# A sparse-attention threshold search: scores computed once per row tile and kept in SBUF, the mask on GpSimd, the front's work buffers apart

**Profiler page.** How to read it: one execution, slowest core, us unless ns; L and a number is a source line. 1 busy time by engine, 2 the same in 40 slices (tenths; PEclk the granted TensorE clock), 3 DMA queues, 4 the chain that set the end, 5 groups by cost and what they waited for, 6 DMA issues and landing times. The chain is left out here.

```text
span 2364.1 us, 27232 instructions
## 1 busy us (share of the span) xinstructions
PE 1754.3 (74%) x8288; PEld 826.3 (35%) x8288; DVE 1877.4 (79%) x4281; ACT 1222.6 (52%) x2609; POOL 115.8 (5%) x146
## 2 busy tenths in 40 slices
PE   2564774878778787878778787878778786767658
PEld 1121121122642246222642256223643255215327
DVE  1535799799887988799887989899987988598662
ACT  1240773467625674467625673467625673466222
POOL 0001000100010000100010000100000000000000
PEclk8695885888879897897878898988877887768779
DMA  5424114010652036110552046100642022202103
GB/s 105 79 50 72 18 33 75 13 20 1 150 111 28 1 106 136 28 20 1 150 111 28 1 110 149 22 9 9 171 77 28 1 72 92 27 1 90 60 0 95
DMA packets 145924, 138.77 MB, mean 59 GB/s; under 512 B 13207, under 2 KB 129255, under 8 KB 145767
## 3 DMA queue, kind: packets, MB, share of 16 engines
q1 hardware_dynamic: 145774, 136.99, 27.0%
HBM read 115.39 MB, written 21.04 MB: 58 GB/s over the span
## 5 line engine op out<-in xcount | busy, mean ns | idle before, releaser
L1296 DVE TENSOR_REDUCE mx<-PS 128x1 f32<-128x512 f32 x512 | 337.3, 682 | 109.8 <-PE PS L763 107.7
L858 PE MATMUL PS<-back_arena 96*128 96x512 bf16 x768 | 318.5, 451 | 141.8 <-ACT back_arena L1137 94.9
L1137 ACT ACTIVATE back_arena<-PS,ntrial 128x512 bf16<-128x512 f32 x512 | 350.6, 696 | 95.3 <-PE PS L858 53.4
L1070 ACT ACTIVATE front_arena<-PS 128x512 f32<-128x512 f32 x512 | 290.9, 616 | 142.3 <-PE PS L775 139.1
L763 PE MATMUL PS<-front_arena 120*128 120x512 f16 x512 | 232.7, 467 | 84.6 <-DMA front_arena<-parts 57.2
L1157 ACT ACTIVATE back_arena<-PS 128x512 f32<-128x512 f32 x256 | 149.1, 597 | 274.6 <-PE PS L922 273.7
L1015 PE MATMUL PS<-xeT,w 128*128 128x128 f32 x1536 | 226.0, 301 | 30.0 <-DVE late_arena L1646 22.8
L775 PE MATMUL PS<-front_arena 121*128 121x512 f16 x512 | 206.7, 429 | 42.5 <-DVE mx L1296 25.2
L1545 DVE SCALAR_TENSOR_TENSOR back_arena<-PS,back_arena 128x512 f32<-128x512 f32 x256 | 167.6, 687 | 84.2 <-ACT back_arena L1157 83.5
L1015 PEld LDWEIGHTS PS<-xeT,w 128*128 128x128 f32 x1536 | 210.2, 212 | 53.6 <-DVE late_arena L1646 25.9
L858 PEld LDWEIGHTS PS<-back_arena 96*128 96x128 bf16 x768 | 75.7, 104 | 380.7 <-ACT back_arena L1137 204.0
(11 more groups left out here) (236 smaller groups left out, 2269.4 us busy)
## 6 DMA issues: line engine op xcount, KB each, us to landing
w<-in_L_ffn_w_kernel SPq DMA_DIRECT2D x128, 344.0 KB, 3.6
front_arena<-parts SPq DMA_DIRECT2D x48, 512.0 KB
wo<-in_L_ffn_wo_kernel SPq DMA_DIRECT2D x64, 320.0 KB, 4.1
parts<-front_arena SPq DMA_DIRECT2D x24, 768.0 KB, 5.3
back_arena<-parts SPq DMA_DIRECT2D x96, 128.0 KB, 6.3
front_arena<-parts SPq DMA_DIRECT2D x48, 128.0 KB
xin<-in_L_attn_x SPq DMA_DIRECT2D x8, 256.0 KB, 15.9
out<-xres SPq DMA_DIRECT2D x8, 256.0 KB, 3.6
```

The source lines that it names most:

```text
L858: return pe.matmul(bank(to), q1s[0:K1, h, qt * 128:(qt + 1) * 128], k1s[0:K1, h, :], start=True, stop=True)
L1070: act.activation(probs0[:, w % RING, :], bank(to[0]), ACT.Exp, scale=SCALE0).then_inc(prob0.sem, prob0.one())
L1137: act.activation(junk[:, n % 2, :], bank(4 + seen % 2), ACT.Sign, bias=ntrial[:, r, i:i + 1], accum_out=signs[:, r, i:i + 1]).then_inc(cou ...
L1296: dve.tensor_reduce(mx0[:, g:g + 1], bank(to[0]), AX.X, ALU.max).then_inc(tile_maxed.sem, tile_maxed.one())
```

**Starting point.**

| | before |
|---|---|
| time, median of three runs | 2356.55 us (2355.85 to 2359.36) |
| profiled execution | 2365.86 us, span 2364.1 us |
| granted TensorE clock, mean | 0.827 of full speed |
| TensorE busy | 1754.3 us, 74% |
| VectorE busy | 1877.4 us, 79% |
| ScalarE busy | 1222.6 us, 52% |
| GpSimd busy | 115.8 us, 5% |

**Task.**

```python
def _L1_attn_ref(x, Wq, bq, Wk, bk, Wv, bv, Wo, bo, Wd, bd, Wg, bg, Wgp, bgp):
    ...
    k = max(int(S * SPARSITY), 1)                      # 51 of 512 scores of a row
    Q, K, V = (heads(Wq, bq), heads(Wk, bk), heads(Wv, bv))
    scores = jnp.einsum('bhqd,bhkd->bhqk', Q, K) * scale
    thr = jax.lax.top_k(scores, k)[0][..., k - 1:k]
    masked = jnp.where(scores >= thr, scores, -jnp.inf)
    probs = jax.nn.softmax(masked, axis=-1)
    attn = jnp.einsum('bhqk,bhkd->bhqd', probs, V)
    ...

x = L0_attn_x                                          # (8, 512, 128) f32
x = x + _L0_attn_ref(_layernorm(x, axis=-1), ...)      # 16 heads, softmax over 512 keys
x = x + _L0_ffn_ref(_layernorm(x, axis=-1), ...)       # top-2 gate of a sequence, x + mix
x = x + _L1_attn_ref(_layernorm(x, axis=-1), ...)      # 8 heads, only the top 51 scores
x = x + _L1_ffn_ref(_layernorm(x, axis=-1), ...)       # 8 experts, top-2, capacity 128
return x
```

**Modification.** Each row tile's scores are computed once. ScalarE copies them from PSUM into one of eight slots in SBUF (`ranked`), counts against the first trial from PSUM, and later counts against the second trial from the slot. The trial is moved for groups of four row tiles instead of eight (`GRP`), and counting runs two groups ahead of ranking. The mask is made by two GpSimd instructions: the first writes -2^60 where a score lies above the second trial, the second adds the score; VectorE reads the result in one of three slots (`work`) instead of two. `below`, `junk` and `work` get SBUF of their own (`ranks`), and so do the work buffers of `proj` and `after` (`front_work`), which shared an arena with the stacked q and k of layer 0. In PSUM the maxima and scores of `attend` alternate between two banks instead of three, its weighted sums go to bank 2, `proj` and `after` use bank 3 alone, and the experts use banks 6 and 7 instead of 0 and 1. Expert weights have two slots instead of three, and the up and down weights are loaded apart. `ORDER` is another table for every engine. Left out of the diff below: that table, semaphores, and further lines that only change a bank's number.

```diff
+FAR = 2.0 ** 60
...
-GRP = TI // 4
+GRP = 4
...
-STREAM = 3
+STREAM = 2
...
     fills, filled = {"max": 1, "maxrow": 1, "score": 1 if maxima else 2, "norm": 1}, 0
     for n, step in enumerate(out):
         fill = fills.get(step[0], 0)
-        out[n] = (*step, [(filled + i) % 3 for i in range(fill)])
+        out[n] = (*step, [(filled + i) % (2 if maxima else 3) for i in range(fill)])
...
-    def counts(r, g):
-
-        return [("count", r, i) for i in range(g * GRP, (g + 1) * GRP)] + [("next", r, g)] * (r == 0)
-
-    out, rest = [("first", 0, 0)] + counts(0, 0), []
-    for r in range(2):
-        for g in range(1 - r, TI // GRP):
-            rest += counts(r, g)
-    per = -(-len(rest) // (TI // 2))
+    def counts(g):
+
+        return [("count", 0, i) for i in range(g * GRP, (g + 1) * GRP)] + [("next", 0, g)]
+
+    out, rest = [("first", 0, 0)] + counts(0) + counts(1), []
     for i in range(0, TI, 2):
+        if i % GRP == 0 and i + 2 * GRP < TI:
+            rest = counts(i // GRP + 2)
         out.append(("rank", 0, i))
-        out += rest[:per]
-        rest = rest[per:]
+        out += rest[:3]
+        rest = rest[3:]
     return out
...
         back_arena = sb("back_arena", [128, 15360])
+        ranks = sb("ranks", [128, 2304])
...
-        dense0 = front_arena[:, 8192:11264].bitcast(F16).rearrange("p (w i t) -> p w i t", w=2, t=S)
+        front_work = sb("front_work", [128, 3904])
+        dense0 = front_work[:, 0:3072].bitcast(F16).rearrange("p (w i t) -> p w i t", w=2, t=S)
         probs0 = front_arena[:, 8192:12288].rearrange("p (w t) -> p w t", w=RING)
...
-        dense1 = front_arena[:, 0:1536].bitcast(BF16).rearrange("p (w i t) -> p w i t", w=2, t=S)
-        full1 = front_arena[:, 1536:2560].rearrange("p (w t) -> p w t", w=2)
...
+        dense1 = front_work[:, 0:1536].bitcast(BF16).rearrange("p (w i t) -> p w i t", w=2, t=S)
+        full1 = front_work[:, 1536:2560].rearrange("p (w t) -> p w t", w=2)
...
-        below = back_arena[:, 4096:4608].rearrange("p (i w) -> p i w", w=WINDOW)
-        junk = back_arena[:, 4608:5120].bitcast(BF16).rearrange("p (w t) -> p w t", w=2)
-        work = back_arena[:, 5120:6144].rearrange("p (w t) -> p w t", w=2)
-        ranked = back_arena[:, 6144:8192].rearrange("p (w t) -> p w t", w=4)
+        below = ranks[:, 0:512].rearrange("p (i w) -> p i w", w=WINDOW)
+        junk = ranks[:, 512:768].bitcast(BF16)
+        work = ranks[:, 768:2304].rearrange("p (w t) -> p w t", w=3)
+        ranked = back_arena[:, 4096:8192].rearrange("p (w t) -> p w t", w=8)
...
+                if b:
+                    sp.wait_ge(score0.sem, score0.at(b, 0))
                 for dst, own, parts in ((k0s, 1, (0, 1, 0)), (q0s, 0, (0, 0, 1))):
-                    if own == 0:
-                        yield
-                        if b:
-                            sp.wait_ge(var_psum.sem, var_psum.at(b - 1, 1))
-                            sp.wait_ge(parts1_out.sem, parts1_out.at(b - 1, 16))
...
                     if n + STREAM < B * E1:
+                        sp.wait_ge(gate_up.sem, gate_up.at(b, 2 * e + 2))
+                        load_up(n + STREAM)
+                    yield
+                    if n + STREAM < B * E1:
                         sp.wait_ge(ye_psum.sem, ye_psum.at(b, e + 1))
-                        load_expert(n + STREAM)
+                        load_down(n + STREAM)
...
+                for what, r, i in steps_rank:
+                    if what == "rank":
+                        yield
+                        pool.wait_ge(trial_ready.sem, trial_ready.at(b, 2 + i // GRP))
+                        for j in (i, i + 1):
+                            pool.wait_ge(rank_copied.sem, rank_copied.at(b, j + 1))
+                            if j >= 3:
+                                pool.wait_ge(rank_done.sem, rank_done.at(b, j - 2))
+                            pool.tensor_scalar(work[:, j % 3, :], ranked[:, j % 8, :], trial[:, 1, j:j + 1], -FAR,
+                                               ALU.is_gt, ALU.mult).then_inc(beyond.sem, beyond.one())
+                        for j in (i, i + 1):
+                            pool.wait_ge(beyond.sem, beyond.at(b, j + 1))
+                            pool.tensor_tensor(work[:, j % 3, :], work[:, j % 3, :], ranked[:, j % 8, :], ALU.add
+                                               ).then_inc(rank_masked.sem, rank_masked.one())
...
-                    if i >= 2:
-                        pe.wait_ge(lo0.sem, lo0.at(b, i - 1))
-                    pe.matmul(bank(2 + i % 2), w, xnT[2][:], start=True, stop=True).then_inc(proj0.sem, proj0.one())
-                yield
-                pe.wait_ge(lo0.sem, lo0.at(b, len(ws) - 1))
-                by_tokens(2 + len(ws) % 2, xnT[2], wv0[:], proj0)
+                    if i >= 1:
+                        pe.wait_ge(lo0.sem, lo0.at(b, i))
+                    pe.matmul(bank(3), w, xnT[2][:], start=True, stop=True).then_inc(proj0.sem, proj0.one())
+                yield
+                pe.wait_ge(lo0.sem, lo0.at(b, len(ws)))
+                by_tokens(3, xnT[2], wv0[:], proj0)
...
                     pe.wait_ge(ones_rows.sem, 32)
-                if b >= 1:
-                    pe.wait_ge(var1_ready.sem, var1_ready.at(b - 1, 1))
-                if b >= 3:
-                    pe.wait_ge(out_ready.sem, out_ready.at(b - 3, 1))
+                if b:
+                    attended(b - 1)
...
-                            mm = pe.matmul(PS[32 * j:32 * j + 32, 3, :], vaug0[:, kt, 4 * g + j, :],
+                            mm = pe.matmul(PS[32 * j:32 * j + 32, 2, :], vaug0[:, kt, 4 * g + j, :],
...
-                turn(xn[0], xnT_psum[0], 2)
+                turn(xn[0], xnT_psum[0], 3)
                 yield
                 pe.wait_ge(xnT_ready[0].sem, xnT_ready[0].at(b, 2))
                 pe.matmul(bank(3), wk1[:], xnT[0][:], start=True, stop=True).then_inc(proj1.sem, proj1.one())
-                pe.matmul(bank(2), wq1[:], xnT[0][:], start=True, stop=True).then_inc(proj1.sem, proj1.one())
                 yield
                 pe.wait_ge(full1_ready.sem, full1_ready.at(b, 1))
+                pe.matmul(bank(3), wq1[:], xnT[0][:], start=True, stop=True).then_inc(proj1.sem, proj1.one())
+                yield
+                pe.wait_ge(full1_ready.sem, full1_ready.at(b, 2))
...
-                n, free = 0, {}
+                n, seen, free = 0, counted.per * b, {}
                 for what, r, i in steps_rank:
-                    yield
+                    seen += {"count": 1, "rank": 2}.get(what, 0)
                     if what == "count":
-                        if i % GRP == 0:
-                            pe.wait_ge(trial_ready.sem, trial_ready.at(b, 1 + r * (1 + i // GRP)))
+                        yield
                         if n % 2 in free:
-                            pe.wait_ge(free[n % 2][0].sem, free[n % 2][1])
+                            pe.wait_ge(counted.sem, free[n % 2])
                         score_rows(i, 4 + n % 2).then_inc(count_tile.sem, count_tile.one())
-                        free[n % 2] = (counted, count_tile.count)
+                        free[n % 2] = seen
                         n += 1
-                    elif what == "rank":
-                        for j in (i, i + 1):
-                            if n % 2 in free:
-                                pe.wait_ge(free[n % 2][0].sem, free[n % 2][1])
-                            score_rows(j, 4 + n % 2).then_inc(rank_tile.sem, rank_tile.one())
-                            free[n % 2] = (rank_copied, rank_tile.count)
-                            n += 1
...
                 if b:
-                    pe.wait_ge(combT_ready.sem, combT_ready.at(b, 0))
-                    pe.wait_ge(xeT_ready.sem, xeT_ready.at(b, 0))
+                    pe.wait_ge(out_ready.sem, out_ready.at(b, 0))
                 pe.wait_ge(edge_split.sem, edge_split.at(b, 3))
...
+                    pe.wait_ge(down_loaded[(E1 * b + e) % STREAM].sem, 32 * ((E1 * b + e) // STREAM + 1))
                     for c in range(FC):
                         n = 128 if c < FC - 1 else FL
-                        mm = pe.matmul(PS[:, 0, HALF:HALF + D], hid[0:n, e % 2, c, :],
+                        mm = pe.matmul(PS[:, 6, HALF:HALF + D], hid[0:n, e % 2, c, :],
                                        wo[0:n, (E1 * b + e) % STREAM, c, :], start=(c == 0), stop=(c == FC - 1))
...
-                if b + 2 < B:
-                    attended(b + 2)
...
-                        pe.wait_ge(stream[slot].sem, 64 * ((E1 * b + e) // STREAM + 1))
-                    for weights, freed, ready, to in ((w0, gelu_ready, up_psum, 0), (w1, hid_ready, gate_up, 1)):
+                        pe.wait_ge(up_loaded[slot].sem, 32 * ((E1 * b + e) // STREAM + 1))
+                    for weights, freed, ready, to in ((w0, gelu_ready, up_psum, 6), (w1, hid_ready, gate_up, 7)):
...
```

(144 more changed lines are left out.)

27 lines of the change are left out of this document (13 added, 14 removed), and 41 rows, old and new, of the table ORDER.

**After the run.** New time over old: 1.396, so slower.

| | before | changed |
|---|---|---|
| time, median | 2357.95 us (2355.85 to 2361.35, 4 runs) | 3299.94 us (3289.26 to 3306.44, 4 runs) |
| ratio | | 1.396, 95% interval 1.393 to 1.400 |
| profiled execution | 2365.86 us, span 2364.1 | 3295.43 us, span 3293.7 |
| granted TensorE clock, mean | 0.827 | 0.740 |
| TensorE / VectorE / ScalarE / GpSimd busy | 1754.3 / 1877.4 / 1222.6 / 115.8 us | 1713.8 / 2294.3 / 1310.0 / 951.4 us |

A forecast was written before the change was run, and what follows sets the result against it. VectorE was taken to bound the kernel; a period about 22 us shorter over eight batches gave about 180 us, 2356 to 2176, plus some 15 us for new waits, partly given back by overlap: 2190 us, range 2080 to 2320.

The forecast's parts named there:

- ScalarE does as much as before, only from other sources: ScalarE's copies and counts in the changed kernel: the amount of work was to stay the same, with only its sources changed.
- eight score slots that wait for GpSimd: SBUF score slots in attention: listed among the new waits that could keep the engines in step and make the kernel slower.
- VectorE keeps about 220 us: VectorE's work a batch: busy 239 to 241 us, less 22.8 for the mask, plus about 3 for small operations.
- Moving the second trial: VectorE, eight groups instead of four: about 16 more small operations at some 0.17 us, about 3 us a batch.
- about 81 us, which fits into the period: GpSimd's mask: 64 operations of 128x512 a batch at 1.27 us each, fitting within the batch's period.
- VectorE stays busy for the same share: Steady stretches: with VectorE busy 240 of 275 us as before, the period falls by about 22 us to 252.
- The stretch of 275 us: Steady stretch of the kernel before, taken as about one batch because it holds 32 masks, one for each row tile.
- The strongest way to the other side: New waits cut VectorE's busy share from 87% to 78%: 282 us a batch, about 2410 us; slower had chance 0.20.
- TensorE loses 212 us of score matmuls: Two of three score matmuls go: two thirds of 318.5 us, 26 us a batch, leaving TensorE about 195 us.

**Why the prediction was wrong.**

The prediction said 2190 us, about 170 us faster; the changed kernel took 3299.94 us, 1.396 times the 2357.95 us before.

**The main cause was not in the sum: six row tiles of each batch are searched twice.** The step that failed is "ScalarE does as much as before, only from other sources": the prediction took the second count from its new source, a slot in SBUF, for the same count, and the eight slots for a question of waiting alone ("eight score slots that wait for GpSimd"). The cost of a wrong count was put at nothing. The slots have three readers: VectorE's row maximum, GpSimd's mask and ScalarE's second count. The copy of row tile i + 8 waits for the first two. The third is ScalarE's own, and there only the order of its program counts; the new order copies three tiles after the first pair of a group of four, when just two slots have had their second count. For tiles 2, 6, 10, 14, 18 and 22 the second count reads another tile's scores, so that in some row the threshold's rank falls outside the 16 values kept, and the tile goes to the path for odd tiles, which computes and searches it anew. In the kernel before that path never ran; in the changed kernel it ran 48 times. The trace shows 98 us a batch for it, with the other engines all but idle and the granted TensorE clock at 0.50 of full speed (1.2 of 2.4 GHz), where TensorE had been busy for 0.6 to 1.2 of 25 us. Two runs show that this is the cost. With nothing but the order of the copies mended, the changed kernel (then called the mended kernel) took 2515.71 us, 784 us less. With nothing but the same six tiles forced through that path, the kernel before took 3145.18 us, 784 us more. That is 83% of the loss of 942 us.

**"VectorE keeps about 220 us": failed, also without the searches.** The mask left VectorE, 182 us in all. But in the mended kernel VectorE was busy for 1849.2 us, 28 us less than the 1877.4 before, where the forecast of 20 us a batch makes 160 us; that is 230 us a batch, against 232 before. The term that was put at nothing is what GpSimd's work does to VectorE's other operations: with the mask put back on VectorE these took 1732.1 us, 117 us less. Moving the second trial was priced at 3 us a batch more, by operations of 0.17 us; in the mean they took 0.25 to 0.39 us, 83 us in all instead of 21, which is 8 us a batch more. Their median stayed at 0.16 to 0.17 us, and a few took up to 1.27 us. Of the 128 operations with two tensors as input that move the trial, 28 were slow: 18 began during GpSimd's addition and took 1.11 to 1.23 us, 10 began in the first 0.2 us of its comparison and took 0.54 to 0.56 us; the 17 in the later part of a comparison took 0.16 to 0.17 us. Scaling the layer norm's rows went from 17.7 to 31.6 us, and more groups followed. The "GPSIMD Engine Reference" of the Trainium skill (section 1, Specifications) says that GpSimd shares its SBUF interfaces with VectorE, with contention for instructions that have two SBUF inputs or run in a two-port mode. The traces agree: the scalar_tensor_tensor on four elements a row, with two SBUF inputs, took 388 ns in the mean with the mask on GpSimd and 163 ns with the mask on VectorE, while MATCH_REPLACE8 stayed at 675 ns against 675 before. The tensor_scalar on four elements, with one such input, went from 164 to 368 ns as well; no run shows in what mode it ran. With the mask put back on VectorE the mended kernel took 2537.93 us, so the hand-over is worth 22 us and not 180.

**GpSimd's mask, "about 81 us, which fits into the period": the size was off, the conclusion held in part.** The addition took 1278 ns, as the 1271 ns of the forecast; the comparison took 2007 ns, so a batch has 105 us of mask and still fits. VectorE waited 52 us in all for it in the mended kernel.

**"VectorE stays busy for the same share": failed.** It fell from 87% (240.3 of 275 us) to 81% (243.1 of 300 us) in the mended kernel. The stretch of 275 us that the forecast took for one batch is a little more than one: the period was 265.5 us. The strongest way to the other side named this, new waits that keep the engines in step with a fall to 78% and 2410 us; the period became 284.3 us against 265.5 before. VectorE's idle time grew by 183 us in all; its waits grew by 73 us at the maxima, 54 us at the counts, 52 us at the mask and 42 us at the experts' Gelu, and others became shorter. The mended kernel is 154 us slower than the kernel before, and the cause of that stays open between the two PSUM banks and the new order of the steps, which were not tried apart.

**ScalarE's amount of work: failed too.** Its busy time grew from 1222.6 to 1309.8 us in the mended kernel. Of these 87 us, 77 are 60 more ACT_TABLE_LOAD of 1283 ns (100 instead of 40), because the new order puts the experts' Gelu between the exponentials of the first attention. No run shows what they cost in time; of the 91.0 us that TensorE waits for those exponentials, 55 us lie in waits that overlap a load.

**TensorE loses 212 us of score matmuls: right, but no gain came of it.** They fell from 318.5 to 113.2 us in the mended kernel. TensorE's busy time fell by 59.5 us only (1754.3 to 1694.8), as other matmuls became longer, and its waits for PSUM banks in the first attention grew.

**What to carry to other kernels.**

When a buffer gets a new reader, list all readers of a slot and find for each the thing that keeps the next writer away, a semaphore or the program's order; an engine's own later read has only the order. A path that depends on the data and never ran is not in the profile: before a change that touches its input, price it from the code, and after the change look first for groups that have no counterpart. Work that is moved to GpSimd can be paid for by VectorE's own operations, here with 117 of 182 us, so price it with a row in which both engines work, and read the longest and the median beside the mean. When the order of an engine's steps is rewritten, count ScalarE's ACT_TABLE_LOAD before and after.

**What the runs showed of the hardware that was not expected.**

- A repeated search took 15.2 us, of which 10 us are its VectorE operations and 5 us the way of TensorE's loop to the next odd tile with its matmul (0.59 us). Leaving the loops took another 6.6 us.
- On GpSimd the comparison with a scalar and a multiplication, with one tensor as input, took 2007 ns on 128x512, longer than the addition of two tensors, 1278 ns.
- VectorE's MAX8 and MATCH_REPLACE8 did not become slower while GpSimd worked (684 and 675 ns). Some operations with two SBUF inputs and some tensor_scalar did, in the mean: the tensor_scalar on 128x512 that compares slot numbers in the routing went from 541 ns to 592 and 653 ns, and on 128x4 the operations for the trial went from 163 to as much as 388 ns. It is single operations that stand still: the median of the scalar_tensor_tensor on 128x4 was 164 ns, the longest 1232 ns, about one GpSimd addition (1278 ns). GpSimd's comparison, though it took 2007 ns, held operations with two tensors as input back only when they began in its first 0.2 us, and then to 0.54 to 0.56 us.
- ScalarE's ACT_TABLE_LOAD took 1283 ns each time, and alternating exponentials with the experts' Gelu brought one for every change.
